# Attention: two split copies moved from VectorE to ScalarE, new orders on all engines, the first transposed norm ahead of most weight loads

## The diff under test

`high_parts` (the cast of the rotated heads) and `swapped_keys` (two small copies for each half of a sequence) are issued by ScalarE and no longer by VectorE. VectorE splits two units' probabilities in one instruction of double width and no longer in two. All engines' programs get new orders within a step; TensorE computes score units 3 and 4 at the start of their own step and no longer at the end of the step before, and transposes units in the order 2, 3, 4, 5. On the DMA-issuing queue, the transpose of the first norm comes ahead of two of the four loads of query weights and of all loads of output weights, and the first load of the residual comes after the first transposed heads. The splits of the output weights are spread over the first steps.

```diff
-        TURN_ORDER = (2, 4, 3, 5)
+        TURN_ORDER = (2, 3, 4, 5)
...
@@ sync @@
-            for k in range(1, STEPS):
-                load_queries(k)
...
-            (loads of wo_stage and of x_res stood here, ahead of turn_xn(0))
...
-                sp.wait_ge(s_p_lo, per_step(b, p, KVS, KVS))
+                sp.wait_ge(s_p_lo, per_step(b, p, 1, 1))
...
+            load_queries(1)
             turn_xn(0)
+            for k in range(2, STEPS):
+                load_queries(k)
+            wo_rows = w_o.rearrange("(s j g d) n -> j s d g n", j=KVS, g=G, d=DH)
+            for j in range(KVS):
+                for s in range(STEPS):
+                    sp.dma_start(wo_stage[j * DH:(j + 1) * DH, s * G:(s + 1) * G, :],
+                                 wo_rows[j, s]).then_inc(s_wo, 16)
             if n_seq > 1:
                 load_next(0)
             for t in range(TT):
                 turn_heads(0, 0, t)
+            sp.dma_start(x_res[:], x[0].rearrange("(t p) d -> p t d", p=P)).then_inc(s_res, 16)
...
@@ gpsimd, step @@
+                if one:
+                    low_values(b, p + 1)
+                    low_parts(b, p + 1, 1)
                 if zero:
                     normalize(b, p, 2)
...
                 if one:
                     normalize(b, p + 1, 0)
-                    low_values(b, p + 1)
...
                     normalize(b, p + 1, 1)
-                if two:
-                    low_parts(b, p + 2, 1)
...
@@ scalar @@
+            def high_parts(b, p, t):
+                act.wait_ge(s_rot, per_step(b, p, 2 * TT, 2 * t + 2))
+                if not before_step(b, p, 1):
+                    act.wait_ge(s_heads_t[t], per_step(b, p, 16, 0))
+                act.activation(stacked[:, t, 0:RH, 0], rotated[:, t].rearrange("p (h d) -> p h d", d=DH), ACT.Copy)\
+                    .then_inc(s_hi, 1)
+
+            def swapped_keys(b, p, t):
+                act.wait_ge(s_lo, per_step(b, p, TT, t + 1))
+                for a in range(2):
+                    last = act.activation(stacked[:, t, RH:RH + KVS, a], stacked[:, t, QS:RH, 1 - a], ACT.Copy)
+                last.then_inc(s_swap, 1)
...
@@ scalar, step @@
-                if one:
-                    high_values(b, p + 1)
                 if zero:
                     exps(b, p, 0)
+                if one:
+                    high_parts(b, p + 1, 0)
+                if norm and p == 0:
+                    rough_rstd(b + 1)
+                if back:
+                    copy_p1(b, p - 1, 3)
+                if zero:
                     exps(b, p, 1)
                 if back:
-                    copy_p1(b, p - 1, 3)
+                    copy_p1(b, p - 1, 4)
                     heads_hi(b, p - 1, 0)
-                    copy_p1(b, p - 1, 4)
+                if one:
+                    swapped_keys(b, p + 1, 0)
+                if back:
+                    copy_p1(b, p - 1, 5)
                 if one:
                     copy_values(b, p + 1, 1)
-                if back:
-                    copy_p1(b, p - 1, 5)
                 if zero:
                     high_probs(b, p, 0)
                     exps(b, p, 2)
+                if one:
+                    high_parts(b, p + 1, 1)
                 if back:
                     heads_hi(b, p - 1, 1)
                 if zero:
                     high_probs(b, p, 1)
...
+                    exps(b, p, 3)
+                if one:
+                    swapped_keys(b, p + 1, 1)
                 if zero:
-                    exps(b, p, 3)
+                    exps(b, p, 4)
+                    exps(b, p, 5)
+                    copy_p1(b, p, 2)
                 if norm and p == 1:
                     high_xn(b + 1)
-                if zero:
-                    exps(b, p, 4)
-                    copy_p1(b, p, 2)
                 if two:
                     copy_values(b, p + 2, 0)
-                if zero:
-                    exps(b, p, 5)
+                    high_values(b, p + 2)
...
@@ vector @@
-            (high_parts and swapped_keys, the same with dve.tensor_copy, and their calls)
...
-            def low_probs(b, p, u):
-                dve.wait_ge(s_p_hi, per_step(b, p, KVS, u + 1))
-                dve.scalar_tensor_tensor(p_parts[:, u, 1].rearrange("p g n -> p (g n)"), probs[:, u], P_SCALE,
-                                         p_parts[:, u, 0].rearrange("p g n -> p (g n)"), ALU.mult,
+            def low_probs(b, p):
+                dve.wait_ge(s_p_hi, per_step(b, p, KVS, KVS))
+                dve.scalar_tensor_tensor(p_parts[:, :, 1].rearrange("p j g n -> p j (g n)"), probs[:, 0:KVS], P_SCALE,
+                                         p_parts[:, :, 0].rearrange("p j g n -> p j (g n)"), ALU.mult,
                                          ALU.subtract).then_inc(s_p_lo, 1)
...
@@ tensor, step @@
+                if zero:
+                    score(b, p, 3)
+                    score(b, p, 4)
                 if back:
                     heads_second(b, p - 1)
+                if two:
+                    project(b, p + 2, 0, parity)
                 if zero:
                     score(b, p, 5)
-                if two:
-                    project(b, p + 2, 0, parity)
                 if back:
                     out_projection(b, p - 1, 0)
+                if one:
+                    score(b, p + 1, 0)
                 if zero:
                     prob_transposes(b, p, 2)
                 if one:
-                    score(b, p + 1, 0)
+                    score(b, p + 1, 1)
+                if zero:
+                    prob_transposes(b, p, 3)
                 if back:
                     out_projection(b, p - 1, 1)
-                if one:
-                    score(b, p + 1, 1)
                 if two:
                     project(b, p + 2, 1, parity)
                 if zero:
                     prob_transposes(b, p, 4)
-                    prob_transposes(b, p, 3)
-                    heads_first(b, p)
                 if one:
                     score(b, p + 1, 2)
                 if zero:
+                    heads_first(b, p)
                     prob_transposes(b, p, 5)
-                if one:
-                    score(b, p + 1, 3)
-                    score(b, p + 1, 4)
```

More of the change, by code:

```diff
@@ L303, in step @@
             def step(b, p, norm):
-                zero, one, two = is_step(b, p) and p >= 0, is_step(b, p + 1) and p >= -1, is_step(b, p + 2)
-                if norm:
+                zero, one, two = is_step(b, p), is_step(b, p + 1), is_step(b, p + 2)
+                if norm and p == 0:
                     square_rough(b + 1)
+                if one:
+                    low_values(b, p + 1)
+                    low_parts(b, p + 1, 1)
                 if zero:
                     normalize(b, p, 2)
-                if norm:
+                if norm and p == 0:
                     times_variance(b + 1)
@@ L446, in step @@
                     high_probs(b, p, 1)
-                if norm and p == 0:
-                    rough_rstd(b + 1)
+                    exps(b, p, 3)
+                if one:
+                    swapped_keys(b, p + 1, 1)
                 if zero:
-                    exps(b, p, 3)
+                    exps(b, p, 4)
+                    exps(b, p, 5)
+                    copy_p1(b, p, 2)
                 if norm and p == 1:
                     high_xn(b + 1)
-                if zero:
-                    exps(b, p, 4)
-                    copy_p1(b, p, 2)
                 if two:
                     copy_values(b, p + 2, 0)
-                if zero:
-                    exps(b, p, 5)
-            for k in range(1, STEPS):
-                high_queries(k)
+                    high_values(b, p + 2)
+            high_queries(1)
             copy_values(0, 0, 0)
             high_values(0, 0)
+            high_queries(2)
             copy_values(0, 0, 1)
+            high_queries(3)
+            high_parts(0, 0, 0)
+            swapped_keys(0, 0, 0)
+            high_parts(0, 0, 1)
+            swapped_keys(0, 0, 1)
             act.wait_ge(s_wo, 16 * KVS * STEPS)
-            for k in range(STEPS):
-                high_out(k)
+            high_out(0)
             copy_values(0, 1, 0)
+            high_values(0, 1)
+            high_out(1)
             for p in range(STEPS):
                 step(0, p, n_seq > 1)
+                if p < 2:
+                    high_out(p + 2)
             if n_seq > 2:
@@ L527, in multiply @@
                 dve.wait_ge(s_proj, per_step(b, p, TT, t + 1))
+                if not before_step(b, p, 1):
+                    dve.wait_ge(s_rot, per_step(b, p - 1, 2 * TT, 2 * t + 2))
                 heads = proj[:, 0:RH * DH].rearrange("p (h d) -> p h d", d=DH)
@@ L532, in multiply @@
                 last.then_inc(s_mult, 1)
[L534 to L545, removed]
             def maxima(b, p, u):
@@ L602, in step @@
             def step(b, p, after, norm, later):
```

(78 more changed lines are left out.)

## The computation

```
x = x + attn(layernorm(x))
    q = (x @ Wq)  -> 32 heads of 64;  k, v = (x @ Wkv) -> 8 heads of 64 each, every one shared by 4 queries
    q = q * cos + rotate_half(q) * sin;  k likewise
    scores = q k^T * 64**-0.5, causal;  attn = softmax(scores)
    out = (attn v) @ Wo
x = x + ffn(layernorm(x))        # gate, 4 of 16 experts, shared expert
```

## Where the time went without the edit

| | before |
|---|---|
| time, median of 3 runs | 1768.13 us (1767.88 to 1770.96) |
| profiled execution, its own time | 1767.73 us |
| its span | 1766.0 us |
| busy of the span: TensorE / VectorE / ScalarE / GpSimd | 89% / 77% / 68% / 66% |
| mean granted TensorE clock | 0.951 |

### One profiled run, no edit

The page is one execution under the profiler, slowest core; times in us unless marked ns, Lnnn a source line. Parts: engine busy times, 40 slices in busy tenths (PEclk is TensorE's granted clock), DMA queues, the critical chain, the costliest instruction groups (busy, mean ns, idle before and its releaser), DMA issues. The chain is left out here.

```text
span 1766.0 us, 42178 instructions
## 1 busy us (share of the span) xinstructions
PE 1578.6 (89%) x12404; PEld 1068.7 (61%) x12405; DVE 1364.7 (77%) x3091; ACT 1204.1 (68%) x4104; POOL 1160.0 (66%) x1200
## 2 busy tenths in 40 slices
PE   2899999999999999999999966578886999999995
PEld 1566666666666666666666645345554777777753
DVE  3999999999999999999999845466575444457755
ACT  3788888888888888888888844345433666666641
POOL 2898999998899999889999930166661000056546
PEclk9899999999999999999999985689898999999998
DMA  6455446564555555455655547633433333368733
GB/s 162 73 98 115 108 96 104 97 106 95 114 108 96 103 98 105 96 114 108 96 102 93 102 103 182 226 108 103 150 123 110 125 125 125 123 190 238 224 111 117
DMA packets 459871, 214.99 MB, mean 122 GB/s; under 512 B 362844, under 2 KB 450029, under 8 KB 459757
## 3 DMA queue, kind: packets, MB, share of 16 engines
q1 hardware_dynamic: 447469, 179.84, 45.5%
q0 software_dynamic: 12288, 33.57, 6.4%
HBM read 70.73 MB, written 54.53 MB: 71 GB/s over the span
## 5 line engine op out<-in xcount | busy, mean ns | idle before, releaser
L300 POOL TENSOR_TENSOR probs<-probs,inverse 128x512 f32<-128x512 f32 x384 | 438.1, 1146 | 44.9 <-DVE inverse L556 41.1
L398 ACT ACTIVATE probs<-scores,bias 128x128 f32<-128x128 f32 (+1 forms) x1024 | 418.8, 417 | 12.5
L1496 POOL DMA_INDIRECT xt<-expert_results,placeu_all x128 | 124.9, 976 | 299.3 <-DMA expert_results<-e_y 254.2
L550 DVE TENSOR_REDUCE negmax<-scores 128x2 f32<-128x512 f32 (+1 forms) x384 | 254.8, 678 | 5.5 <-PE scores L734 5.5
L281 POOL TENSOR_TENSOR rotated<-products 128x320 f32<-128x320 f32 x256 | 219.0, 876 | 46.4 <-DVE products L530 46.2
L1074 POOL DMA_INDIRECT token_rows<-rows,placeu x128 | 129.0, 1008 | 156.5 <-DVE placeu L1226 119.8
L734 PE MATMUL scores<-heads_t 128*128 128x128 f16 (+1 forms) x2048 | 229.2, 247 | 0.0
L288 POOL TENSOR_TENSOR stacked<-rotated,stacked 128x640 f16<-128x640 f32 x128 | 207.0, 1617 | 33.3 <-DVE stacked L538 33.3
L714 PE MATMUL proj<-wq_hi,xn_t 128*128 128x512 f16 x512 | 190.9, 386 | 32.1 <-DMA xn_t<-xn_parts 26.1
L530 DVE TENSOR_TENSOR products<-proj,table 128x640 f32<-128x640 f32 x256 | 196.8, 808 | 19.4 <-PE proj L715 19.4
L398 ACT ACTIVATION_READ_ACCUMULATOR probs<-scores,bias 128x1 f32 x1024 | 204.3, 200 | 0.0
(11 more groups left out here) (216 smaller groups left out, 3556.8 us busy)
## 6 DMA issues: line engine op xcount, KB each, us to landing
e_x_in<-token_rows SPq DMA_DIRECT2D x160, 128.0 KB
expert_results<-e_y SPq DMA_DIRECT2D x160, 128.0 KB
token_rows<-zeros SPq DMA_DIRECT2D x64, 128.0 KB, 2.0
gu<-_ffn_expert_gate_up_dram SPq DMA_DIRECT2D x16, 352.0 KB
x_in<-in_L_attn_x_dram SPq DMA_DIRECT2D x16, 256.0 KB, 3.1
x_res<-in_L_attn_x_dram SPq DMA_DIRECT2D x16, 256.0 KB, 3.1
x_scratch<-x_out SPq DMA_DIRECT2D x16, 256.0 KB, 2.4
x<-x_scratch SPq DMA_DIRECT2D x8, 512.0 KB, 4.8
```

What stands on the lines that cost most here:

```text
L300: pool.tensor_tensor(pr, pr, inverse[:, u, 0:heads].unsqueeze(2).broadcast_to([P, heads, keys]), ALU.mult).then_inc(s_norm, 1)
L398: last = act.activation(probs[:, u, h * keys:(h + 1) * keys], scores[u % 3][:, h * keys:(h + 1) * keys], ACT.Exp, bias=bias[:, u, h:h + 1] ...
L550: dve.tensor_reduce(negmax[:, u, 0:heads], scores[u % 3][:, :].rearrange("p (h k) -> p h k", k=keys), AX.X, ALU.max, negate=True).then_inc ...
```

## Measured

Faster: a run takes 2.1% less time than it did.

| | before | after |
|---|---|---|
| time, median | 1769.16 us (1767.88 to 1770.96) | 1731.03 us (1729.36 to 1732.32) |
| ratio after / before | | 0.9786, 95% interval 0.9773 to 0.9800 |
| span of the profiled execution | 1766.0 us | 1727.6 us |
| busy amid attention (160 to 960 us): TensorE / VectorE / ScalarE / GpSimd | 97.1 / 95.9 / 83.8 / 90.5% | 98.6 / 77.5 / 97.8 / 92.2% |

What follows compares the result with a forecast made beforehand. The prediction took TensorE to bound the kernel, with ScalarE nearly full: 1768 us less 16 us in the attention steps and 10 us at the start gives 1742 us, within 1720 to 1776 us.

Steps and rivals of the forecast that it cites:

- Unloading a nearly full VectorE wins gaps of TensorE and slack in its busy time: Attention steps: VectorE gives up 3.1 us of a step to ScalarE; TensorE's idle time and modelled slack limit the gain.
- The step's gain, put at 0.25 us and 16 us in all: Attention: a step was to fall from 15.5 to 15.25 us, winning 16 us over 64 steps.
- ScalarE at 15.2 us of a step: Attention: two casts and four copies, 2.1 us, were to bring ScalarE from 13.1 to about 15.2 of 15.5 us.
- TensorE stays the bound: Attention: TensorE, busy 15.1 of 15.5 us, was to keep limiting the step despite a nearly full ScalarE.
- The start, put at 10 us: Program start: first norm's transpose, issued at about 9 us, lands at 15 to 18; 8 to 11 us won, 10 taken.
- The danger, ScalarE waiting 0.8 us more in a step: Attention: ScalarE's waits for other engines make a step 16.0 us and the kernel 1790 us; chance of slower 0.19.

## Afterwards

### Why the prediction held in time and missed in parts

The kernel was forecast faster, 1742 us within 1720 to 1776; it took 1731.0. The main cause of the measured gain is that the cast and the copies left VectorE's program: issuing them from ScalarE, with all other orders of the kernel before kept, took 28.8 us off (1769.4 to 1740.6 us, a step of 15.28 to 14.81 us). The first norm's early transpose took 11.4 us off: with the old order of the loads put back the changed kernel needed 1742.4 instead of 1731.0 us. The remaining new orders gave nothing measurable: the move alone took 1740.6 us, the move with all new orders but the old start 1742.4.

- **Unloading a nearly full VectorE wins gaps of TensorE and slack in its busy time: right.** TensorE's idle time fell by 0.24 us of a step and its modelled busy time by 0.22. With the two functions on ScalarE, ghost copies of the same shapes at their old places on VectorE, which nothing waited for, made the step 15.38 us again instead of 14.81, and the kernel 1778.9 instead of 1740.6 us. But the load is not all: with only the copies of the keys back on VectorE in the changed kernel, VectorE was 89% busy and the step 15.33 us, with GpSimd waiting 86 us of 800 for reciprocals and ScalarE 68 us for maxima. How much of the gain is load, how much is place and how much is GpSimd's relief (busy for 13.8 us of a step before, 13.2 with the move alone) was not taken apart.
- **The step's gain, put at 0.25 us and 16 us in all: mis-sized.** It measured 0.46 us, 27.6 us over the 60 steps between the first and the last output. Two numbers beneath it were off. The step before was taken as 248 us / 16 = 15.5 us; the spacing of the outputs gives 15.28. And within the bound from TensorE's idle share and slack the 0.25 us were chosen, not worked out, so that the nearness of the time is in part luck. What went were waits behind VectorE: between 160 and 960 us TensorE's matmuls had waited 18.1 us for normalized probabilities, which need VectorE's reciprocals, and ScalarE 48.3 us for the transposes that follow and 18.2 us for VectorE's maxima; with the move alone these are 0, 11.0 and 0 us. The wait of TensorE's weight loads for exponentials stayed (42.2 and 43.8 us), so the gain didn't come from it. With the ghost copies the step was long again while these waits returned only in part (0, 10.0 and 12.2 us), so they tell where the time was lost in the kernel before and not that it can be lost only there.
- **ScalarE at 15.2 us of a step: too high.** It is busy for 782 of 800 us, 14.5 us of a 14.82 us step, 1.7 us more than before (671 of 800 us at 15.28, 12.8). The single estimates were good: 0.65 us for a cast, measured 0.63 from start to next start; 0.20 for a copy, measured 0.39 for two. But they were added to 13.1 us, the busy time worked out with a step of 15.5 us, where it was 12.8. The other 0.4 us are probably the gaps that closed: an instruction ahead of a gap counts at its full 0.73 us, one ahead of another only 0.63; that was not taken apart. The Trainium skill, "ScalarE: Activation LUTs", section "What ACT_TABLE_LOAD costs", states that ScalarE's activations, one right behind the other, overlap by about 93 ns; the trace agrees (0.73 us long, the next 0.63 us after its start).
- **TensorE stays the bound: wrong.** With 8 of the 24 matmuls of a step's output projection left out, 0.64 us of TensorE's busy time, the changed kernel's step fell by 0.06 us, from 14.82 to 14.76. ScalarE stayed 98% busy and waited for others for 2.9 us of 800 (3.3 in the changed kernel), while the waits of TensorE's matmuls for ScalarE's copies grew from 6.1 to 28.0 us. ScalarE is the engine that the changed kernel waits for; TensorE, at 98.6%, looked fuller. What relief of ScalarE would bring is open: the swapped keys put back on VectorE gave 1764.6 us, but there VectorE's program held up maxima and reciprocals.
- **The start, put at 10 us: right in mechanism, near in size, with a landing put too late.** It measured 11.4. The transpose, forecast to land at 15 to 18 us, was issued at 9.0 and landed at 12.0, 3.0 us after its issue instead of 11.3. So the first projection, at 14.0 instead of 26.1 us, waits for the weights' low halves and no longer for the transpose, and of these 12.1 us 11.0 are left at the first output.
- **The danger, ScalarE waiting 0.8 us more in a step: didn't come.** In the changed kernel ScalarE's waits are 0.06 us of a step. Such waits do arise when order and load clash: with both functions back on VectorE under the new orders, ScalarE waited 2.1 us in a step for maxima and the kernel took 1862.6 us.

### What to carry to other kernels

Where four in-order engines are each busy for over 80%, try to move work from a nearly full one to the one with most room, even if that one becomes nearly full; here it was worth 28.8 us, and a full reordering of all engines nothing on top that shows. Look at what stands behind the moved work in an engine's program too: the copies of the keys alone, put back on VectorE in the changed kernel, cost 34 us although VectorE was 89% busy. Take the length of a step from the spacing of an instruction that occurs once in a known number of steps, not from a window and a count. Which of two engines at 98% is the bound is found by taking work away from one and by looking which of them still waits, not by comparing shares.

### What the runs showed of the hardware that was not expected

VectorE's copies between SBUF tiles stretch when GpSimd is already at work: the same copy took 180 to 1027 ns and the same cast 453 to 1381, on ScalarE 298 to 340 and 732 to 747. In the kernel before, a cast that began 0.16 us ahead of a GpSimd instruction lasted 0.46 us; two copies that began 0.50 us into one lasted 1.13 us together and ended 0.15 us after it:

```profile
503.02 0.46 DVE L538 CAST stacked<-rotated 128x640 f16<-128x640 f32 x1
...
503.18 1.20 POOL L300 TENSOR_TENSOR probs<-probs,inverse 128x512 f32<-128x512 f32 x1 [0.32 <-DVE inverse L556]
...
506.15 1.48 POOL L300 TENSOR_TENSOR probs<-probs,inverse 128x512 f32<-128x512 f32 x1
...
506.65 1.13 DVE L544 COPY stacked<-stacked 128x128 f16<-128x128 f16 x2
```

At their shortest, two casts and four copies would be 1.6 us of a step; their busy time came to 3.1 us before, so about half of it was standing still. The ghost copies, which wait for no semaphore, stretched as well (a cast from 454 to 1332 ns). The Trainium skill, "SBUF — State Buffer", section "SBUF: two separate sides", states that VectorE, in some modes or with two inputs in SBUF, shares a pair of ports with GpSimd, which the instruction that starts first holds to its end while the other blocks, and that ScalarE never waits there. The trace agrees: the stretched copies ended just behind GpSimd's instruction, and ScalarE's hardly vary. So a busy time of VectorE beside a busy GpSimd holds waits that no list of waits shows.

The first norm's transpose took 11.3 us to land when it was issued behind all weight loads, and 3.0 us when issued ahead of most of them.
